# Unread transposes ahead of the first products, the split of the weights reordered, and other PSUM banks in a three-stage transformer kernel

## The edit

- TensorE runs 21 transposes of the identity, which nobody reads, ahead of the first tile's own transposes, 2 ahead of the second tile's and 6 behind them (they write bank 5). The first product no longer waits for the rest `lo0` of the first weights, only its third term does.
- VectorE makes the rests of pieces 1 and 2 and the high part of piece 5 after the normalisation of tile A of the next round, no longer before the statistics. The feed-forward weights (`staged(0)`) are split at the end of round 0, not inside it; the others follow in rounds 1, 1, 2 and 3. The load of `stage` stands behind the loads of the next tiles.
- In attention the place that is left out of the ring of banks comes ahead of the four query products, no longer behind the transposes of the keys. In the last half the transposes back (`yT`) take bank 3. In the half before it VectorE normalises tile 0 of the feed-forward network later.
- At the end the last tile's transposes back take bank 6 and don't wait for VectorE's addition of the tile before.

```diff
--- before.py
+++ after.py
@@ -291,6 +291,9 @@
         def norm_ps(U, n):
             return ps[7 if (U, n) == ("B", 0) else 6]
 
+        def back_ps(U, n):
+            return ps[6 if (U, n) == ("B", 2 * NI - 1) else 7]
+
         def low_bits(k):
 
             a, b = PIECES[k]
@@ -476,7 +479,7 @@
                 kt((turn(), turn()), o)
                 bank = turn()
                 if hh:
-                    job(bank, f"yT{hh - 1}", "dve", f"y{hh - 1}")
+                    job(OB[0] + 1 if last else bank, f"yT{hh - 1}", "dve", f"y{hh - 1}")
                     dve.append(f"y{hh - 1}")
                 transposed((turn(), turn()), e)
                 if last:
@@ -504,6 +507,7 @@
                 for h in range(2):
                     phi(turn(), f"K{o + 1}.{h}")
                 outputs(o)
+                turn()
                 for j in range(4):
                     if j == 3:
                         dve.append(f"kf{o + 1}.0")
@@ -511,7 +515,6 @@
                 for h in range(2):
                     values(turn(), o + 1, h)
                 kt((OB[0] + 1, turn()), o + 1)
-                turn()
                 transposed((turn(), turn()), o)
                 state_products(o + 1, (turn(), turn()))
             X = phase(1, pe=pe, act=act, dve=dve, pool=pool)
@@ -578,10 +581,6 @@
 
                         wait(sp, f"dve_res{U}", "res", off + i - 1)
                         sp.dma_start(xres[u][:, :, :], res[i * 2 + u]).then_inc(in_res[u], 16)
-                    if n == 0:
-
-                        wait(sp, "dve_wa", "lo", i)
-                        sp.dma_start(stage[:, :], t["attn"][i]).then_inc(in_a, 16)
                     if i + 2 < NI:
                         for u, U in enumerate(PAIR):
 
@@ -591,6 +590,10 @@
 
                         wait(sp, "dve_xnA", "xn", off + i + 1)
                         sp.dma_start(ax[:, :, :], view(x1_d)[0]).then_inc(in_ax, 16)
+                    if n == 0:
+
+                        wait(sp, "dve_wa", "lo", i)
+                        sp.dma_start(stage[:, :], t["attn"][i]).then_inc(in_a, 16)
                     for u, U in enumerate(PAIR):
 
                         wait(sp, f"dve_res{U}", "res", off + i)
@@ -705,10 +708,11 @@
                 def back(u, U, n):
 
                     wait(pe, f"act_y{U}", "y", n)
-                    wait(pe, f"dve_res{before(U, n)[0]}", "res", before(U, n)[1])
-                    transposes(ps[7], [yf[u][:, q * P:(q + 1) * P] for q in range(Q)], T[f"pe_y{U}"], "T")
-
-                def product(job, col, hi_in, lo_in, terms, ready=None):
+                    if back_ps(U, n) is ps[7]:
+                        wait(pe, f"dve_res{before(U, n)[0]}", "res", before(U, n)[1])
+                    transposes(back_ps(U, n), [yf[u][:, q * P:(q + 1) * P] for q in range(Q)], T[f"pe_y{U}"], "T")
+
+                def product(job, col, hi_in, lo_in, terms, ready=None, third=None):
 
                     name, U, m, x, n = job
                     if job in f["prior"]:
@@ -719,17 +723,20 @@
                         if ready:
                             wait(pe, ready, f"lo{k}", n)
                         for j, (x_, w) in enumerate(((hi_in, wh), (lo_in, wh), (hi_in, wl))[:terms]):
+                            if third and j == 2:
+                                pe.wait_ge(*third)
                             ins = nc.tensor.matmul(b[:, :], w[:, col(k):col(k) + P], x_[:, k, :],
                                                    start=(k == 0 and j == 0), stop=(k == ks[-1] and j == terms - 1))
                     ins.then_inc(*T[f"pe_{name}{U}"].step("y" if name == "W3" else f"{x}{m}"))
 
-                def first(u, U, n, terms, ms=range(KT)):
+                def first(u, U, n, terms, ms=range(KT), third=None):
                     hi_in, lo_in = (a[u][:, :].rearrange("p (k n) -> p k n", k=1) for a in (nh, nl))
 
                     wait(pe, f"low_n{U}", "lo", n)
                     for m in ms:
                         for x, w in (("g", W1), ("v", W2)):
-                            product(("L1", U, m, x, n), lambda k: w + m * P, hi_in, lo_in, terms)
+                            product(("L1", U, m, x, n), lambda k: w + m * P, hi_in, lo_in, terms,
+                                    third=third if (m, x) == (0, "g") else None)
 
                 def hidden(h, u, U, n, terms):
 
@@ -742,8 +749,8 @@
                     product(("W3", U, 0, "", n), lambda k: W3 + k * P, ah[u][0], al[u][0], terms, f"pool_H2{U}")
 
                 if head:
-                    weight(0)
-                    first(0, "A", off, terms, range(KT - 1))
+                    pe.wait_ge(*weights["dve"].done("hi0", 0))
+                    first(0, "A", off, terms, range(KT - 1), weights["dve"].done("lo0", 0))
                     head()
                     first(0, "A", off, terms, range(KT - 1, KT))
                     return
@@ -1108,9 +1115,16 @@
                 ffn_pe()
                 tern_pe(ffn3, terms)
 
+            def unread(count):
+                for _ in range(count):
+                    nc.tensor.transpose(ps[5][:, 0:P], ident[:, :], ident[:, :])
+
             all_before(pe, weights)
-            for u, U in enumerate(PAIR):
+            for (u, U), count in zip(enumerate(PAIR), (21, 2)):
+                unread(count)
                 tern_norm(u, U, 0)
+            unread(6)
+
             def flag_sum():
                 pe.wait_ge(*weights["act"].done("sum5", 0))
                 pe.wait_ge(*weights["dve"].done("sum4", 0))
@@ -1500,7 +1514,7 @@
                     dve.wait_ge(in_res[u], 16 * (nf * NI + 1 + n - off))
 
                     dve.wait_ge(out_x[u], 16 * (nf * NI + 1 + n - off))
-                    added(u, ps[7][:, :]).then_inc(*T[f"dve_res{U}"].step("res"))
+                    added(u, back_ps(U, n)[:, :]).then_inc(*T[f"dve_res{U}"].step("res"))
 
                 if nf == 0:
                     for u, U in enumerate(PAIR):
@@ -1541,9 +1555,6 @@
                     low_sum(2)
                     gated(0, "A", off, (lambda: low_sum(4), lambda: high(2), lambda: high(3), lambda: high(4)))
                     gated(1, "B", off)
-                    low(1)
-                    low(2)
-                    high(5)
                 else:
                     for m in (0, 2):
                         wait(dve, "pool_f1", f"lo{m}", LAST)
@@ -1555,26 +1566,31 @@
                     if more:
                         for u, U in enumerate(PAIR):
                             stats(u, U, n + 1)
-                        for u, U in enumerate(PAIR):
-                            normalise(u, U, n + 1)
+                        normalise(0, "A", n + 1)
+                        if (nf, i) == (0, 0):
+                            low(1)
+                            low(2)
+                            high(5)
+                        normalise(1, "B", n + 1)
                     elif start:
                         start()
-                    if nf == 0:
-
-                        if n == 0:
-                            for k in (3, 4, 5):
-                                low(k)
+                    if (nf, i) == (0, 0):
+                        for k in (3, 4, 5):
+                            low(k)
+                    elif nf == 0:
+
                         wait(dve, "act_H2A", "hi1", n)
-                        staged(i if i == 0 else i + 1)
+                        staged((1, 3, 4)[i - 1])
                     if start and not more:
                         attention_norm(0)
                     for u, U in enumerate(PAIR):
                         if more:
                             gated(u, U, n + 1)
                         residual(u, U, n)
-                    if nf == 0 and n == 0:
-                        dve.wait_ge(*weights["act"].done("flag", 0))
-                        staged(1)
+                    if nf == 0 and i < 2:
+                        if i == 0:
+                            dve.wait_ge(*weights["act"].done("flag", 0))
+                        staged((0, 2)[i])
 
             def f_stats(t):
 
@@ -1818,9 +1834,6 @@
                         f_norm_low(0)
                     if hh:
                         residual(hh - 1)
-                    if hh + 2 == NHALF:
-                        after("dve", f"y{hh - 1}")
-                        f_normalise(0)
                     for j in range(2):
                         low_outputs(e, j)
                     accumulated(o)
@@ -1829,6 +1842,9 @@
                     masked(o)
                     if c == 0 and i + 1 < NT:
                         once(i + 1)
+                    elif hh + 2 == NHALF:
+                        after("dve", f"y{hh - 1}")
+                        f_normalise(0)
                     if last:
                         f_normalise(2)
                         f_split(0, ("lo1",))
```

## The program it belongs to

```python
# x: (4, 1024, 128) float32; ternary weights w1,w2 (512x128), h1,h2 (512x512), w3 (128x512), each with a scale per row
def ffn(x):
    h = silu(tlin(x, w1)) * tlin(x, w2)
    h = gelu(tlin(h, h1))
    h = gelu(tlin(h, h2))
    return tlin(h, w3)

def attn(x):                       # 16 heads of 64
    q, k, v = phi(ln1(x) @ Wq), phi(ln1(x) @ Wk), ln1(x) @ Wv     # phi = elu + 1
    S, z = cumsum(k v^T, time), cumsum(k, time)                   # causal linear attention
    x = x + (q S / max(q z, 1e-6)) @ Wo
    return x + gelu(ln2(x) @ Wf1) @ Wf2

x = x + 0.5 * ffn(layernorm(x))
x = x + attn(layernorm(x))
x = x + 0.5 * ffn(layernorm(x))
```

## Where the time went without the edit

| what | value |
|---|---|
| median of 3 runs | 819.98 us (818.83 to 820.84) |
| the profiled execution | 821.32 us, its span 819.6 us |
| TensorE (PE) busy | 790.0 us, 96% of the span |
| VectorE (DVE) busy | 578.6 us, 71% |
| ScalarE (ACT) busy | 558.1 us, 68% |
| GpSimd (POOL) busy | 353.0 us, 43% |
| PE in the chain that ended last | 81% |
| granted TensorE clock, whole span | 0.999 |

### Its profile

How to read it: one execution, slowest core, us unless ns; L and a number is a source line. 1 busy time by engine, 2 the same in 40 slices (tenths; PEclk the granted TensorE clock), 3 DMA queues, 4 the chain that set the end, 5 groups by cost and what they waited for, 6 DMA issues and landing times.

```text
span 819.6 us, 27796 instructions
## 1 busy us (share of the span) xinstructions
PE 790.0 (96%) x11690; PEld 671.7 (82%) x11690; DVE 578.6 (71%) x1332; ACT 558.1 (68%) x1005; POOL 353.0 (43%) x281
## 2 busy tenths in 40 slices
PE   4999999999999999999999999999999999999997
PEld 3777878887788888898888898888888788888885
DVE  7977665556878798787797878889789673728210
ACT  4677887778555666656665656665688787877774
POOL 2897989782001001010100101000155697979784
PEclk9999999999999999999999999999999999999999
DMA  7013020201001001010010101102024320201010
GB/s 244 1 41 88 26 77 14 70 9 53 16 3 40 13 0 52 0 52 0 1 51 0 52 0 39 51 0 56 24 79 116 91 65 14 65 13 40 10 43 28
DMA packets 56700, 33.53 MB, mean 41 GB/s; under 512 B 1984, under 2 KB 55232, under 8 KB 56640
## 3 DMA queue, kind: packets, MB, share of 16 engines
q1 hardware_dynamic: 56640, 32.79, 13.8%
HBM read 22.29 MB, written 10.49 MB: 40 GB/s over the span
## 4 chain that ended last, share of the span: by engine, by line
PE 81%; ACT 8%; POOL 3%; issue 3%; DVE 3%; ACTq 0%; DVEq 0%
PE ps L722 34%; PE ps L908 17%; PE ps L684 9%; PE ps L802 5%; PE ps L971 4%; PE ps L998 4%; PE ps L982 4%; PE ps L954 4%; ACT ee L1307 3%; ACT rr L1308 3%; POOL alA L1895 1%; ACT vt L1329 1%; POOL alB L1895 1%; ACT gate L1165 0%; DVE full L1475 0%
## 5 line engine op out<-in xcount | busy, mean ns | idle before, releaser
L1307 ACT ACTIVATE ee<-ps 128x512 f32<-128x512 f32 x128 | 78.4, 613 | 101.1 <-PE ps L908 98.7
L1895 POOL TENSOR_TENSOR alA<-full,ahA 128x512 fp32r<-128x512 f32 x82 | 111.1, 1368 | 57.0 <-DVE ahA L1483 25.6
L1988 POOL TENSOR_TENSOR as<-as,power 128x4 f32<-128x4 f32 x16 | 19.0, 1188 | 270.6 <-DVE as L1690 239.4
L1895 POOL TENSOR_TENSOR alB<-full,ahB 128x512 fp32r<-128x512 f32 x84 | 112.0, 1345 | 22.8 <-ACT ahB L1186 7.7
L1475 DVE SCALAR_TENSOR_TENSOR full<-ps,sc,gate 128x512 f32<-128x512 f32 x64 | 46.6, 747 | 97.1 <-PE ps L722 60.1
L722 PE MATMUL ps<-ahA,wh 128*128 128x512 f32 x288 | 113.3, 394 | 0.0
L722 PE MATMUL ps<-ahB,wh 128*128 128x512 f32 x288 | 113.3, 393 | 0.0
L722 PE MATMUL ps<-alA,wh 128*128 128x512 f32 x288 | 112.2, 390 | 0.0
L722 PE MATMUL ps<-alB,wh 128*128 128x512 f32 x288 | 112.2, 390 | 0.0
L1185 ACT ACTIVATE full<-ps,sc 128x512 f32<-128x512 f32 x86 | 59.5, 692 | 33.7 <-PE ps L722 19.7
L1308 ACT ACTIVATE rr<-ps 128x512 f32<-128x512 f32 x128 | 79.1, 618 | 0.0
(11 more groups left out here) (189 smaller groups left out, 2178.1 us busy)
## 6 DMA issues: line engine op xcount, KB each, us to landing
wst<-in_ternary SPq DMA_DIRECT2D x5, 512.0 KB, 7.7
stage<-in_attn SPq DMA_DIRECT2D x4, 512.0 KB, 4.2
xlnA<-x_scratch SPq DMA_DIRECT2D x8, 256.0 KB, 2.8
axr<-x_scratch SPq DMA_DIRECT2D x8, 256.0 KB, 3.1
yx_scratch<-ay SPq DMA_DIRECT2D x8, 256.0 KB, 2.3
xs_scratch<-axs SPq DMA_DIRECT2D x8, 256.0 KB, 2.4
xlnA<-yx_scratch SPq DMA_DIRECT2D x8, 256.0 KB, 2.8
xlnB<-yx_scratch SPq DMA_DIRECT2D x8, 256.0 KB, 3.0
```

Of the source, the lines that this page charges most:

```text
L1307: nc.scalar.activation(ee[k][:, :], src[:, :], ACT.Exp).then_inc(*X["act"].step(f"e_{name}"))
L1895: return nc.gpsimd.tensor_tensor(dst, src, hi.bitcast(F32), ALU.subtract)
```

## Timing with the edit

The edit saved 1.6% of the run time.

The changed kernel takes 806.26 us (806.17 to 807.66, 4 runs) against 820.12 us for the kernel before in the same runs: ratio 0.9837, 95% interval 0.982 to 0.9854, or 13.9 us less by the medians. The forecast was 812.2 us, with a range from 808.5 to 816 us; the direction was right and the size far too small.

What follows compares the result with a forecast made beforehand. TensorE, busy 96% of the span, was taken to bound the kernel, so only idle time and slow products could be won. Terms 2.0 + 1.2 + 3.0 + 1.1 + 0.5 = 7.8 us gave 812.2 us, range 808.5 to 816.

Steps and rivals of the forecast that it cites:

- Attention: Attention: fourteen 0.24 us waits for the values' evacuation hold the transposes; leaving the place out earlier wins 3.0 of 3.3 us.
- Prologue: Before and during the first products: faster pace 2.9 us, with the first-weights wait 4.3 us; capped by VectorE, counted 2.0 us.
- The cap: Prologue: VectorE, summing and splitting weights between its gated products, limits the gain from 4.3 us to 2.0 us.
- the reading of 1.7 us of idle: Prologue: VectorE idles only some 1.7 us in the stretch of products up to 18.8 us.
- Round 0: Round 0: later splits remove the 0.9 us second-tile wait, moved feed-forward split wins part of yfA's 1.4 us; together 1.2 us.
- Passage: Passage: bank 3 for yT removes the 1.6 us nlA wait, but next transposes wait for ScalarE; 1.1 us won.
- End: End: last transposes wait 0.88 us, the last 0.55 us of it for VectorE's addition; 0.5 us won.
- The other side, about 822 us: GpSimd and VectorE hand back the prologue's gain, query products wait for ScalarE up to 0.3 us each; slower, chance 0.04.

## Review

### Why the forecast of 812.2 us was too high

The kernel became 13.9 us faster (820.12 to 806.26 us), nearly twice the 7.8 us forecast. The main cause is the place left out of the bank ring of attention: that line alone, put into the kernel before, gives 814.86 us, 5.2 us less. The second is the 29 unread transposes (816.53 us alone, 3.5 us less; 809.38 us, 3.1 us more, when only they are taken out of the changed kernel). The third is the order of VectorE's splits (808.78 us, 2.5 us more, with the old order). These make about 11 us; the traces put 1.4 us more on the later normalisation of the feed-forward network's tile 0, in the passage from attention to that network, and 0.5 us on the last bank. Some 1 us is not assigned. Against the forecast the largest gaps are the start of attention (nothing forecast, 3.0 us in the traces) and the ring (3.0 us forecast, 5.2 us measured). No run changes alone that normalisation, the last bank, or the wait for the rest of the first weights, which now holds only the third term; these shares are read from traces.

- **Attention, forecast 3.0 us, measured 5.2 us: right mechanism, size wrong.** The forecast took the fourteen recorded idles of 0.24 us, in which the transposes of the outputs wait for ScalarE's copy of the values, at face value. From start to start of the two groups of transposes the wait cost 0.40 us (1.27 against 0.87 us). The idle is measured from a modelled end of the group ahead, and without the wait the groups overlap.
- **Start of attention, forecast nothing, 3.0 us in the traces: the step that was missing.** TensorE stopped four times near there, 2.8 us in all, of which 2.0 us lie in the stretch of these 3.0 us. The profile puts the stops down to "issue", and the forecast gave no sum to them. They go with where TensorE's instructions fall in the blocks of code that are loaded. 29 transposes put in where they bring no faster pace leave one stop of 0.85 us in place of the 2.8 us, and the stretch ends 2.66 us sooner, while the changed kernel without its transposes has all four stops, 3.8 us. So the unread transposes won by their number as well as by their work. This part is luck of placement: it would move with any change that adds instructions ahead. Its size is known to about 1 us only: the changed kernel without its transposes is 4.8 us behind in the traces, but 3.1 us by the medians.
- **Prologue, forecast 2.0 us for the unread transposes and the later wait: the pace came, the size is uncertain.** Products start 0.23 us apart almost from the first on. With the other parts in place the transposes are worth 1.24 us by the end of round 0, far below the 2.9 us by which the forecast shortened the products alone, and on the old kernel about 2 us (2.45 us in the trace, of which about 0.5 us is the earlier landing of the first load). The cap was put on VectorE, which in the changed kernel is busy 7.97 of the 8 us from 10 to 18 us. But TensorE's largest waits there are for ScalarE (0.70 and 0.48 us), against 0.34 us for VectorE, so which of them caps the gain is open. Nor does the reading of 1.7 us of idle hold for the products up to 18.8 us: VectorE was busy 5.35 of these 6.31 us, which leaves 1.0 us.
- **Round 0, forecast 1.2 us, measured 2.2 us at the end of round 0 and 2.5 us in all.** The forecast counted only part of TensorE's wait of 1.4 us for ScalarE's read-out of tile A's last layer as won; all of it went. VectorE's split of the feed-forward weights had run beside GpSimd's rests, one of which took 2.27 us beside it and 1.29 us without it. ScalarE waited 5.8 us for GpSimd between 40 and 62 us with the old order, and not at all with the new one. A new wait of 1.4 us, for the high part of the second hidden layer's weights, did not undo this: with the old order put back TensorE waits 0.9, 0.5 and 1.4 us in round 0 in its place. That run put the whole old order back, so the share of the feed-forward split alone is argued from these rows.
- **Passage, forecast 1.1 us, measured 1.4 us, by another part of the change.** The forecast credited the move of the last half's transposes back to bank 3, which removes a wait of 1.6 us for VectorE's `nlA`. With that move alone taken back the passage is only 0.2 us slower in the trace, and the kernel takes 807.35 us, 0.8 to 1.1 us more with overlapping spreads. ScalarE's copy of the keys comes last in place of that wait (0.7 us), and in the changed kernel a stop of 0.59 us for "issue" followed; without the unread transposes that stop is not there and the passage ends 0.8 us sooner, so there the placement of the code cost time. What won, by the traces, is that VectorE normalises tile 0 of the feed-forward network later, which the forecast left out: 1.4 us are already there when the read-out of the fifteenth half ends, also with the bank put back.
- **End, forecast 0.5 us for the last transposes that no longer wait for VectorE's addition, measured 0.5 us.** From the start of the last product to the end of the last addition it is 3.06 us before (812.55 to 815.61 us) and 2.56 us after (798.15 to 800.71 us).
- **The other side, about 822 us, did not come**: no wait of a query product for ScalarE is among TensorE's waits, and the prologue's gain was handed back only in part.

### What to carry to other kernels

A short wait on an engine that otherwise runs without a gap costs more than its recorded idle: measure it from start to start against a place where the same pair runs without a wait. Don't skip "issue" rows in a stretch of many short instructions. If they sit in the middle of equal work, look for loads of code. When an experiment adds or takes away instructions, run one that keeps their number. And before a VectorE job is put into a pause of VectorE, see whether GpSimd is the engine that the others wait for there.

### What the runs showed of the hardware

**Code loads stop TensorE in stretches of short matmuls.** The page of the profile shows 31 packets of 0.51 MB in all on the instruction queue, 16 KB each. In the trace of before one starts in the half microsecond from 202.0 us and one in that from 208.5 us (answers for the DMA in these two windows: queue, packets, MB, share):

```profile
q8 instruction: 1, 0.02, 16.7%
...
q8 instruction: 1, 0.02, 15.5%
```

TensorE's stops end at 204.72 and 211.30 us, so 2.6 to 2.7 us after the load began (202.01 and 208.68 us), though the packet itself took 1.2 to 1.3 us. In the trace of after a load starts at 226.64 us and the stop ends at 228.93 us. In all eight traces every stop of 0.2 us or more for "issue" from 200 us on ends 2.2 to 2.9 us after such a load began. That the loads are for TensorE shows in their spacing too: between the loads at 30.1 and 249.8 us of the kernel before there are 16 intervals with 4119 recorded weight loads and matmuls, 257 for each (258 in the trace of after). Most loads stop nothing: 27 of the 31 of before go without such a stop. The Trainium skill, page "Advanced Engine Details and Errata", section "ISA Cache", has lines of 16 KB, 256 instructions each; the 16 KB and the 257 instructions agree with it. By that figure, 29 transposes with their weight loads, 58 instructions, would move a block's edge by about a quarter of a block, an estimate from that page.

**TensorE's pace.** Behind the first 21 unread transposes the tile's own transposes took 0.65 us for four, against 1.09 us before, and the products ran 0.23 us apart almost from the first on. Without them the products started 0.43 us apart until 16.6 us. The trace's record of the granted clock begins, at the full level, at 6.54 us in the changed kernel, at 16.68 us in that kernel without the transposes and at 18.59 us in the kernel before; in the last two that is where the faster spacing sets in. Ahead of it there is no record, and the page shows 9 tenths all the same. The two spacings stand about as 1.2 to 2.4 GHz. The clock can also fall again after a short idle: with the old order of the splits TensorE waited 0.47 and 1.35 us between 58.0 and 60.6 us, and the granted clock was 0.5, its lower level, from 61.77 to 65.18 us (timeline of that kernel, the end of this stretch):

```profile
64.30 0.63 PE L728 MATMUL ps<-alB,wh 128*128 128x512 f32 x1
64.73 0.60 PE L728 MATMUL ps<-ahB,wh 128*128 128x512 f32 x1
65.16 0.41 PE L728 MATMUL ps<-alB,wh 128*128 128x512 f32 x1
65.40 0.40 PE L728 MATMUL ps<-ahB,wh 128*128 128x512 f32 x1
```

The trace of before has the same two waits, 2.7 us later, and no fall. The Trainium skill, page "TensorE: Matmul & The Clock Gate", Part 1, says that an idle array runs at half its clock until activity releases it; the start of each trace agrees.

**GpSimd is held up beside VectorE.** The same GpSimd subtraction took 2.27 us beside a VectorE subtraction with both inputs in SBUF and 1.29 us alone. The Trainium skill, page "SBUF — State Buffer", section "SBUF: two separate sides", describes a port pair that one of the two holds for a whole instruction; this pair of rows agrees.
